# The first attention by tiles of four heads, interleaved with the next tiles' projections and another chunk's output projection

**Profile.** How to read it: one execution, slowest core, us unless ns; L and a number is a source line. 1 busy time by engine, 2 the same in 40 slices (tenths; PEclk the granted TensorE clock), 3 DMA queues, 4 the chain that set the end, 5 groups by cost and what they waited for, 6 DMA issues and landing times. The chain is left out here.

```text
span 5108.5 us, 86609 instructions
## 1 busy us (share of the span) xinstructions
PE 3917.5 (77%) x34498; PEld 3056.3 (60%) x34498; DVE 3256.4 (64%) x3200; ACT 1477.7 (29%) x2724; POOL 1298.9 (25%) x750
## 2 busy tenths in 40 slices
PE   0379888998887987765667776677978788886888
PEld 0257666776676876654444444444756666765776
DVE  8764456454554665465999999996655455554444
ACT  1432222222221003312444444442123333331000
POOL 2322333122320000000555555551002222230000
PEclk9788778987787999977999999998999899998999
DMA  0320000000020000000000000001010000002000
GB/s 24 141 75 26 18 10 26 27 27 18 10 118 18 0 0 0 9 0 37 34 35 34 34 34 34 34 0 72 0 50 1 2 2 2 2 2 79 18 18 26
DMA packets 18216, 140.14 MB, mean 27 GB/s; under 512 B 3772, under 2 KB 4424, under 8 KB 6504
## 3 DMA queue, kind: packets, MB, share of 16 engines
q1 hardware_dynamic: 17896, 135.48, 6.8%
HBM read 109.65 MB, written 24.76 MB: 26 GB/s over the span
## 5 line engine op out<-in xcount | busy, mean ns | idle before, releaser
L325 PE MATMUL banks<-arena 128*128 128x260 bf16 x4096 | 1143.4, 279 | 134.0 <-DVE arena L379 81.7
L326 PE MATMUL banks<-arena 128*128 128x260 bf16 x4096 | 1135.9, 277 | 11.4 <-issue 11.4
L327 PE MATMUL banks<-arena 128*128 128x260 bf16 x4096 | 1135.3, 277 | 0.0
L1579 POOL TENSOR_TENSOR arena<-arena 128x1040 f32<-128x1040 f32 x256 | 629.3, 2458 | 1293.5 <-POOLq L1507 867.1
L1677 PE MATMUL banks<-arena 128*128 128x260 f32 x2048 | 562.9, 423 | 229.5 <-DVE arena L1612 228.7
L1677 PEld LDWEIGHTS banks<-arena 128*128 128x128 f32 x2048 | 402.0, 205 | 388.7 <-DVE arena L1612 324.7
L1600 DVE TENSOR_TENSOR_SCAN arena<-banks,arena 128x1040 f32<-128x1040 f32 x256 | 591.7, 2311 | 8.4 <-issue 5.1
L325 PEld LDWEIGHTS banks<-arena 128*128 128x128 bf16 x4096 | 401.4, 98 | 238.6 <-issue 120.5
L1640 ACT ACTIVATE banks<-arena 128x256 f32<-128x256 f32 x1024 | 426.1, 463 | 377.2 <-DVE arena L1600 377.2
L326 PEld LDWEIGHTS banks<-arena 128*128 128x128 bf16 x4096 | 406.1, 99 | 101.6 <-issue 13.6
L327 PEld LDWEIGHTS banks<-arena 128*128 128x128 bf16 x4096 | 399.9, 98 | 69.8
(11 more groups left out here) (259 smaller groups left out, 6270.0 us busy)
## 6 DMA issues: line engine op xcount, KB each, us to landing
arena<-bc_scratch SPq DMA_DIRECT2D x8, 4160.0 KB, 13.7
arena<-h_scratch SPq DMA_DIRECT2D x16, 1040.0 KB, 5.0
arena<-in_qkv_w SPq DMA_DIRECT2D x12, 1024.0 KB, 4.9
h_scratch<-arena SPq DMA_DIRECT2D x1, 8320.0 KB, 22.4
out_h<-arena SPq DMA_DIRECT2D x8, 1040.0 KB, 3.9
arena<-in_base_w SPq DMA_DIRECT2D x8, 1024.0 KB, 8.1
h_scratch<-arena SPq DMA_DIRECT2D x7, 1040.0 KB, 4.6
arena<-h_scratch SPq DMA_DIRECT2D x1, 7280.0 KB, 21.1
```

The costliest lines, as they stand in the source:

```text
L325: pe.matmul(out, w_of(k, 0), x_of(k, 0), start=first and k == 0, stop=False)
L326: pe.matmul(out, w_of(k, 0), x_of(k, 1), start=False, stop=False)
L327: mm = pe.matmul(out, w_of(k, 1), x_of(k, 0), start=False, stop=last and k == kts - 1)
L1579: g.tensor_tensor(st[i % ST], ux[:, m, :].unsqueeze(1).broadcast_to([P, UN, CT]), words(BC_AT + slot * BC_W + q * UW, UN, CT), ALU.mult).t ...
```

**Starting point.**

| | before |
|---|---|
| median of 3 runs | 5108.79 us |
| the profiled execution: its own time / its span | 5110.28 us / 5108.5 us |
| TensorE busy / VectorE / ScalarE / GpSimd | 3917.5 / 3256.4 / 1477.7 / 1298.9 us |
| mean granted TensorE clock | 0.876 |

**Task.**

```python
def _L0_attn_ref(hidden_states, qkv_w, qkv_b, out_w, out_b):
    ...
    qkv = hidden_states @ qkv_w + qkv_b
    q, k, v = jnp.split(qkv, 3, axis=-1)
    ...
    q = _rope(q, cos, sin)
    k = _rope(k, cos, sin)
    scores = jnp.einsum('bqhd,bkhd->bhqk', q, k) * scale
    ...
    scores = scores + (1.0 - causal) * MASK_VAL
    probs = jax.nn.softmax(scores, axis=-1)
    ctx = jnp.einsum('bhqk,bkhd->bqhd', probs, v).reshape(b, s, e)
    return ctx @ out_w + out_b
...
    h = h + _L0_attn_ref(_layernorm(h, axis=-1), L0_attn_qkv_w, L0_attn_qkv_b, L0_attn_out_w, L0_attn_out_b)
```

**Modification.** The loop body is turned into steps, one for each tile of four heads. In a step, TensorE does the q, k and v blocks of tile k, the scores of tile k-1, the turns and products of tile k-2, and, from the third step of a chunk on, blocks of the output projection of the chunk before. The chunks 0 and 1 are written out, the other six are a loop over pairs, and two part steps with the last output projection follow. All q, k, v blocks go to one bank (g_ps); rotations, turned values and one output block to another (r_ps). The weights come by 256 columns of all input rows: three pieces ahead of the steps, the other thirteen within the first eight. The split of the normalized chunk into high part and rest goes half to ScalarE. The per-engine orders come from one list, order_of; S is scores, turn the turning of v, P the turning of probabilities, O the product with v.

```diff
+        h_ahead = xc
+        g_ps, r_ps = PS[:, 7, 0:CT], PS[:, 0, 0:CT]
+        pt_ps, o_ps = PS[0:S, 5, 0:QT * S], PS[:, 6, 0:CT]
...
+        wo3 = T["out_w"].rearrange("p (k n) -> p k n", k=KT)
+        COLS = 2 * P
+        units = []
+        for r in range(D // COLS):
+            cols = slice(r * COLS, (r + 1) * COLS)
+            for x in (2, 0, 1):
+                at = slice(x * D + r * COLS, x * D + (r + 1) * COLS)
+                units.append((w_v[:, :, :, cols] if x == 2 else w_qk[:, :, :, at], w3[:, :, at]))
+        NQKV = len(units)
+        for r in range(D // COLS):
+            cols = slice(r * COLS, (r + 1) * COLS)
+            units.append((w_out[:, :, :, cols], wo3[:, :, cols]))
+        UNIT_OF = {(x, r): 3 * r + i for r in range(D // COLS) for i, x in enumerate((2, 0, 1))}
+        AHEAD = {0: (3,), 1: (4, 5), 2: (6,), 3: (7, 8), 4: (9,), 5: (10, 11), 6: (12, 13), 7: (14, 15)}
...
+        OUT_AT = {2: (0,), 3: (1,), 4: (2,), 5: (3,), 6: (4,), 7: (5, 6, 7)}
...
+        def order_of(t):
...
+            items = [("S", 0, 0), ("top", 0, 0), ("turn", 0, 0)]
+            if t in LN_AT_STEP:
+                items.append((LN_AT_STEP[t], 0, 0))
+            items += [("gemm", 0, 0), ("P", 0, 0), ("gemm", 0, 1)]
+            if t in (1, 3):
+                items.append(("mean" if t == 1 else "var", 0, 0))
+            items += [("gemm", 0, 2), ("P", 1, 0), ("O", 0, 0), ("gemm", 0, 3), ("P", 2, 0), ("O", 1, 0),
+                      ("gemm", 1, 0), ("gemm", 1, 1), ("P", 3, 0), ("O", 2, 0), ("gemm", 1, 2), ("exp", 0, 0),
+                      ("sum", 1, 0), ("gemm", 1, 3), ("O", 3, 0), ("rope", 0, 0), ("ctx", 0, 0), ("gemm", 2, 0),
+                      ("gemm", 2, 1)]
+            outs = [("out", m, i) for m in OUT_AT.get(t, ()) for i in range(4)]
+            if not outs:
+                items.append(("rope", 1, 0))
+            items += [("gemm", 2, 2), ("gemm", 2, 3)]
+            if outs:
+                items.append(("rope", 1, 0))
+            items.append(("norm", 0, 0))
+            if t == 1:
+                items.append(("square", 0, 0))
+            if t == KT - 1:
+                items.append(("split", 0, 0))
+            return items + outs
+
+        ATTEND = ("S", "top", "turn", "P", "O", "exp", "ctx", "norm")
+
+        def steps_of(k0, c):
+
...
+        def s_p(pe, c, k):
+
+            await_(pe, rl_done, c, k, 1)
+            await_(pe, mask_done, c, k - 1)
+            for b in range(CB):
+                for j in range(4):
+                    rows, at = slice(32 * j, 32 * j + 32), slice(b * S, (b + 1) * S)
+                    for q_part, k_part in ((0, 0), (0, 1), (1, 0)):
+                        mm = pe.matmul(PS[0:S, 1 + j, at], q_s[k % 2][rows, q_part, at], k_s[k % 2][rows, k_part, at],
+                                       start=q_part + k_part == 0, stop=q_part == 1)
+            mm.then_inc(score_done.sem, 1)
+
+        def turn_p(pe, c, k):
...
+        def p_p(pe, c, k, u):
+
+            if u == 0:
+                pe.wait_ge(norm_done.sem, norm_done.at(c, k))
+                await_(pe, pt_done, c, k - 1, 3)
+            else:
+                pe.wait_ge(pt_done.sem, pt_done.at(c, k, u - 1))
+            for j in range(4):
+                mm = pe.transpose(pt_ps[:, j * S:(j + 1) * S], s_buf[k % 2][:, j, u, :], const("ident", S)[:, 0:S])
+            mm.then_inc(p_done.sem, 1)
+
+        def o_p(pe, c, k, u):
+
+            pe.wait_ge(pt_done.sem, pt_done.at(c, k, u))
+            if u == 0:
+                await_(pe, rest_done, c, k - 1)
+                pe.wait_ge(vt_done.sem, vt_done.at(c, k))
+            for j in range(4):
+                mm = pe.matmul(o_ps[32 * j:32 * j + 32, u * S:(u + 1) * S],
+                               v_all[k % 2][:, u * P + 32 * j:u * P + 32 * j + 32], pt_all[u % 2][:, j * S:(j + 1) * S],
+                               start=True, stop=True)
+            mm.then_inc(o_done.sem, 1)
...
+        def steps_p(pe, c, k0, chunk, par):
+            for t, k, what, x, i in steps_of(k0, c):
+                if what == "S":
+                    s_p(pe, c, k - 1)
+                elif what == "turn":
+                    turn_p(pe, c, k - 1)
+                elif what == "P":
+                    p_p(pe, c, k - 2, x)
+                elif what == "O":
+                    o_p(pe, c, k - 2, x)
+                elif what == "gemm":
+                    if i == 0:
+                        if x:
+                            pe.wait_ge(ev_done.sem, ev_done.at(c, k, x - 1))
+                        else:
+                            await_(pe, ev_done, c, k - 1, 2)
+                            outs = OUT_AT.get((t - 1) % KT)
+                            if outs and (c is not None or k - 1 >= KT):
+                                pe.wait_ge(res_done.sem, res_done.at(c, (k - 1) // KT * KT - KT + outs[-1]))
+                            if t == 0:
+                                pe.wait_ge(SX.sem, SX.at("lo", chunk))
+                        if c is None and k < KT and t % 2 == 0:
+                            pe.wait_ge(WV.sem, WV.at(f"lo{UNIT_OF[x, t // 2]}"))
+                    w = w_v if x == 2 else w_qk
+                    col = (x % 2) * D + t * P
+                    for kt in (2 * i, 2 * i + 1):
+                        for w_part, x_part in ((0, 0), (0, 1), (1, 0)):
+                            mm = pe.matmul(g_ps, w[:, kt, w_part, col:col + P], xs[0][:, x_part, kt, :],
+                                           start=kt == 0 and w_part + x_part == 0, stop=kt == KT - 1 and w_part == 1)
+                    if i == 3:
+                        mm.then_inc(gemm_done.sem, 1)
+                elif what == "rope":
+                    pe.wait_ge(ev_done.sem, ev_done.at(c, k, x))
+                    if x:
+                        pe.wait_ge(rs_done.sem, rs_done.at(c, k, 0))
...
+                        await_(pe, vt_done, c, k - 1)
+                        if t == 1:
+                            pe.wait_ge(LV.sem, LV.at("center", chunk + 1))
+                        if t == 3:
+                            pe.wait_ge(LV.sem, LV.at("n1", chunk + 1))
+                    pe.matmul(r_ps, const("rotate"), raw_qk[x], start=True, stop=True).then_inc(rot_done.sem, 1)
+                elif what in ("mean", "var"):
...
+                elif what == "out":
+                    if i == 0:
+                        if x == 0:
+                            pe.wait_ge(rest_done.sem, rest_done.at(c, k0 - 1))
+                            if c is None:
+                                pe.wait_ge(WV.sem, WV.at(f"lo{len(units) - 1}"))
+                        if x == 6:
+                            pe.wait_ge(rs_done.sem, rs_done.at(c, k, 1))
+                        elif x == 7:
+                            pe.wait_ge(res_done.sem, res_done.at(c, k0 - KT + 5))
+                        else:
+                            pe.wait_ge(ev_done.sem, ev_done.at(c, k, 2))
+                    mm = out_p(pe, out_bank(x), 1 - par, x, (2 * i, 2 * i + 1), i == 0, i == 3)
+                    if i == 3:
+                        mm.then_inc(out_done_p.sem, 1)
...
+                elif what == "split":
+                    a.wait_ge(gemm_done.sem, gemm_done.at(c, k, 2))
+                    a.wait_ge(LV.sem, LV.at("out", chunk + 1))
+                    QH.here = 0
+                    a.activation(xs[0][:, 0], xn, ACT.Copy).then_inc(QH.done("hi"), 1)
...
+        LAST_BANK = (7, 0, 1, 2, 3, 4, 7, 0)
...
+                steps_p(pe, None, 0, 0, 0)
+                steps_p(pe, None, KT, 1, 1)
+                with pe.Fori(0, NC - 2, 2) as even:
+                    for slot in range(2):
+                        steps_p(pe, even, (2 + slot) * KT, even + (2 + slot), slot)
+                s_p(pe, None, END - 1)
+                turn_p(pe, None, END - 1)
+                for u in range(4):
+                    p_p(pe, None, END - 2, u)
+                    if u:
+                        o_p(pe, None, END - 2, u - 1)
+                o_p(pe, None, END - 2, 3)
+                pe.wait_ge(rest_done.sem, rest_done.at(None, END - 2))
+                pe.wait_ge(res_done.sem, res_done.at(None, END - KT - 1))
+                pe.wait_ge(vt_done.sem, vt_done.at(None, END - 1))
+                pe.wait_ge(mask_done.sem, mask_done.at(None, END - 1))
+                for m in range(6):
+                    out_p(pe, PS[:, LAST_BANK[m], 0:CT], 1, m, range(KT - 1), True, False)
+                for u in range(4):
+                    p_p(pe, None, END - 1, u)
+                    if u:
+                        o_p(pe, None, END - 1, u - 1)
+                o_p(pe, None, END - 1, 3)
+                pe.wait_ge(rest_done.sem, rest_done.at(None, END - 1))
+                for m in range(KT):
+                    if m >= 6:
+                        pe.wait_ge(res_done.sem, res_done.at(None, END - KT + m - 6))
```

(180 more changed lines are left out.)

399 lines of the change are left out of this document (154 added, 245 removed).

**After the run.** Faster: a run takes 4.7% less time than it did.

The changed kernel takes 4867.56 us (median of 4 runs, 4863.55 to 4869.64) against 5109.11 us (4 runs, 5104.52 to 5112.59): a ratio of 0.9527, 95% interval 0.9513 to 0.9542, 241.5 us less. The profiled executions have spans of 5108.5 and 4867.9 us, 240.6 apart.

| stretch | before | forecast | after |
|---|---|---|---|
| first projection begins at | 281.9 | 240 | 238.2 |
| first chunk | 163.4 | 125 | 137.7 |
| the other seven chunks | 7 x 161.5 | 7 x 133 | 7 x 135.1 |
| draining the last steps, last output projection | in the chunks | 40 | 41.8 |
| last residual add of the stage ends at | 1575.7 | 1336 | 1363.2 |

A forecast was written before the change was run, and what follows sets the result against it. TensorE was taken to set the pace in the first attention: start 240, first chunk 125, seven chunks of 133 and draining 40 end the stage at 1336 instead of 1576, 240 us gained; 4870 us forecast, range 4805 to 4960.

The forecast's parts named there:

- The clock near 1.00 in the mixed stream: First attention: dense work holds TensorE's clock near 1.00, making the attention's 47.32 us at 0.60 worth about 28 a chunk.
- A step of 14.8 us of TensorE work and 1.8 of stalls, 133 us a chunk: Chunk of eight steps: 68 + 28 + 22 = 118 us of TensorE work, plus estimated stalls, 133 us in all.
- VectorE doesn't take over: First attention: VectorE has 83 us in a chunk, 10.4 a step, below TensorE's 14.8, so it doesn't set the pace.
- The first chunk in 125 us, with thirteen weight pieces in it: First chunk: thirteen weight pieces of 2.29 us each on VectorE move into it; about 125 us.
- the forecast's 118 us of work: TensorE work per chunk: projections 68, attention 28 at full clock, output projection 22 us.
- Projections begin near 240: Start of first attention: projections start after three of sixteen weight pieces; splitting begins at 233.7, so near 240.
- Draining in 40 us: End of first attention: draining two steps and the last projection costs about 40 us.
- The stage ends at 1336, a gain of 240 us: First attention stage: 240 + 125 + 7 x 133 + 40 = 1336 instead of 1576, a gain of 240 us.

**Why the prediction was right.**

The forecast was 4870 us; 4867.56 was measured. The main cause was as forecast: in the old order TensorE stood idle or at half clock in the first attention, and the change fills that time with matmuls of other tiles. The number that shows it: with the same instructions and the same three tiles in flight, but the turns of the probabilities and the products with v put together at the start of each step instead of between the projection blocks, the kernel takes 5099.4 us, so 232 of the 241 us are gone. A step then takes 20.1 us instead of 15.9, with waits for copies and with the clock down behind them (0.90 over a chunk instead of 0.98). From the other side: in the old order, about 36 us of added matmuls per chunk lengthened the attention by only about 4 us and lifted its clock from 0.56 to 1.00. That room is what the change uses; a chunk became 26.4 us shorter (161.5 to 135.1), 12.5 of it idle time of TensorE and 13.9 busy time, for about as many matmuls at a mean clock of 0.98 instead of 0.81.

Point by point:

- The clock near 1.00 in the mixed stream: right, 0.98 over seven chunks. Holding it up in the old order with matmuls of no use left the kernel at 5110.1 us, as before, since these took the time that the clock gave back. How much a higher clock alone would give, without the waits being filled, stays open.
- A step of 14.8 us of TensorE work and 1.8 of stalls, 133 us a chunk: the sum came close, 135.1, but its two terms were off in opposite directions. TensorE is busy 127.2 us in a chunk where the sum had 118, and idle 7.8 where it had about 15. Some 5 us of the work are a misreading: the projections keep TensorE busy for 72.7 us, not 68. A chunk's work at full clock is about 123 us by the run with extra matmuls (159.5 us busy, 36 of them added work), an estimate. The other 4 us are in part the clock of 0.98; the rest of them is not explained. Of the 55 us of idle time in seven chunks, 34 are behind the two steps of each chunk that have no output block: there the scores wait 2.4 us for k's rotation and its four vector operations, and the clock dips (0.79 in such a slice of 8 us).
- VectorE doesn't take over: right, 91 of 134 us.
- The first chunk in 125 us, with thirteen weight pieces in it: mis-sized, 137.7. With all weights split ahead it still took 127.6 us, so the pieces cost 10 us. The first chunk has no output blocks at all, as there is no chunk before it: in that run TensorE was busy in it for 108.9 us at a mean clock of 0.91, where the forecast's 118 us of work less 22 of output projection leave 96, and the scores waited eight times for k's rotation, 15.9 us in all.
- Projections begin near 240: right, 238.2. Undoing it (all weights split ahead) gave 4907.9 us, so the column blocks are worth 40 us.
- Draining in 40 us: right, 41.8.
- The stage ends at 1336, a gain of 240 us: this is the step that failed, by 27 us. It ended at 1363.2, a gain of 212.4: 12.7 us were missing in the first chunk and 14.5 in the other seven; the start and the draining were each within 2 us.

The total came out because two things that the sum had left out brought 28 us: 5.2 in the passage to the next stage, and 23.0 in later stages whose code is unchanged. In the passage, the trace of before has ScalarE, which takes up the next stage's weights, waiting for TensorE's instruction stream until 5.5 us behind the last residual add, and the trace of after until 0.3 us behind it; no run tried why. The 23 us are not due to the new order. In the kernel before, TensorE stalled for up to 4.1 us at three turns of the last stage's loop and ran at half clock afterwards; the three chunks behind these turns hold 20.7 of the 23 us. With 32 matmuls added ahead of the first attention, where TensorE waits anyway, the later stages lost 38 us, and the first attention's own loop gained 31, because seven stalls of 2.8 us, with slow matmuls behind them, had appeared at its turns: 5113.0 us in all. Moving TensorE's program moves such stalls; the change moved it, and they were gone. So the mechanism was right and the nearness of 2 us was luck: the stage's gain was over-estimated by 27 us, and 28 came from elsewhere.

**What to carry to other kernels.**

Where one engine's short dependent links alternate with dense matmuls, measure the room first: add matmuls of no use at the links and see how much fits before the time grows; that, less what the added work costs, is an estimate of what interleaving can give (here 36 us less 4, of which the change got 26.4 a chunk). Then place the links between matmul blocks one by one, since having tiles in flight without it gave nothing here (165.9 us a chunk, against 161.5 in the old order); and look for the steps that lack filling work, for those keep the wait and lose the clock too. When a change lengthens or shortens a looped program, compare the unchanged stages as well, before the whole difference is put down to the change.

**What the runs showed of the hardware.**

At every turn of the first attention's loop TensorE pauses, 1.6 to 2.0 us each in the kernel before. The longer stalls behind some turns were not expected: 2.6 to 4.1 us in which TensorE waits for nothing that the profile shows, within 5 us behind the turn, followed by matmuls 0.22 us apart instead of 0.11. They appeared at all seven turns of the first attention's loop when 32 matmuls were added ahead of it, with 96 too, and vanished from the last stage's in both. What causes them stays open; the runs show only that the program's place decides.

The granted clock stayed at 1.00 (2.4 GHz) through an attention in which TensorE was busy 65.95 of 70 us; its mean was 0.88 at 60.59 of 72 and 0.56 at 46.72 of 65.5, in the same order of the same work with eight, four and no extra matmuls at each place. The Trainium skill, "TensorE: Matmul & The Clock Gate", in its part on the clock gate, says that the throttled state is the default and activity releases it; these three stretches agree, with a higher mean clock where more matmuls were added.
